# Tail of a three-stage image kernel: tiles on two banks, weight copies moved, work cut in halves

**Profiler page.** One profiled execution on the slowest core, in us unless ns is written; L12 is line 12 of the kernel. 1 busy time (PEld: TensorE's weight loads), 2 busy tenths in 40 slices (PEclk: granted clock), 3 DMA queues, 4 the chain that ended last, 5 costly groups with the idle time before them and its releaser, 6 DMA issues.

```text
span 1309.4 us, 50781 instructions
## 1 busy us (share of the span) xinstructions
PE 992.3 (76%) x22310; PEld 807.6 (62%) x22310; DVE 829.8 (63%) x1651; ACT 773.7 (59%) x1431; POOL 688.0 (53%) x652
## 2 busy tenths in 40 slices
PE   4577785868788766998778758997887767787784
PEld 3455564656556655887466546886465656556684
DVE  5766757685766855557658746557578657446254
ACT  2676665777577572667767554667577545245352
POOL 2564545565645485444855693436755766003274
PEclk9689797998799787999988878999898878798997
DMA  6702130132100222364110322652110320444513
GB/s 161 158 24 53 54 68 23 68 56 68 28 26 19 58 80 76 113 176 119 48 48 24 97 72 70 172 167 63 48 41 25 108 82 3 133 132 142 162 43 95
DMA packets 142733, 104.80 MB, mean 80 GB/s; under 512 B 43649, under 2 KB 125890, under 8 KB 142002
## 3 DMA queue, kind: packets, MB, share of 16 engines
q1 hardware_dynamic: 138194, 92.68, 26.1%
q0 software_dynamic: 4320, 8.86, 2.3%
HBM read 76.32 MB, written 25.19 MB: 78 GB/s over the span
## 4 chain that ended last, share of the span: by engine, by line
PE 50%; ACT 17%; DVE 16%; issue 8%; POOL 7%; DMA 2%; SPq 0%; DVEq 0%; POOLq 0%; ACTq 0%
PE ps L1011 13%; PE ps L995 10%; PE ps L1226 6%; ACT xsb L1374 6%; PE ps L1019 5%; PE ps L1238 4%; DVE asb L1715 4%; ACT asb L1392 2%; POOL ysb L868 2%; PE ps L951 2%; POOL picked L834 2%; DVE ysb L1706 2%; DVE region L1942 2%; DVE x_tok L1985 2%; ACT region L1464 2%
## 5 line engine op out<-in xcount | busy, mean ns | idle before, releaser
L868 POOL TENSOR_TENSOR ysb<-ysb,rw 128x576 f32<-128x576 f32 x300 | 336.5, 1143 | 345.5 <-DVE ysb L1706 345.3
L995 PE MATMUL ps<-xsb,ysb 64*64 64x96 f32 x11008 | 328.6, 270 | 121.4 <-DVE asb L1715 30.1
L995 PEld LDWEIGHTS ps<-xsb,ysb 64*64 64x64 f32 x11008 | 278.3, 149 | 181.9 <-issue 89.0
L1374 ACT ACTIVATE xsb<-xsb,pick 128x576 f32<-128x576 f32 (+1 forms) x480 | 336.7, 751 | 5.2
L1715 DVE COPY asb<-ps 128x960 f32<-128x960 f32 (+1 forms) x208 | 215.9, 1044 | 115.9 <-PE ps L1011 106.0
L857 POOL TENSOR_TENSOR ysb<-rw,count 128x576 f32<-128x576 f32 (+1 forms) x150 | 174.8, 1165 | 70.6 <-PE ps L995 70.0
L1011 PE MATMUL ps<-asb,vd 32*32 32x258 f32 x8192 | 185.0, 391 | 24.4 <-issue 13.0
L1383 ACT ACTIVATE osp<-ps 128x258 f32<-128x258 f32 x128 | 43.0, 444 | 249.2 <-PE ps L1011 249.2
L1011 PEld LDWEIGHTS ps<-asb,vd 32*32 32x32 f32 x8192 | 124.6, 103 | 74.2 <-issue 42.4
L1464 ACT ACTIVATE region<-ps,b_col 128x128 f32<-128x128 f32 x368 | 104.9, 369 | 103.3 <-PE ps L1226 103.1
L1692 DVE TENSOR_TENSOR xsb<-rw,ps 128x576 f32<-128x576 f32 (+1 forms) x150 | 108.0, 720 | 54.7 <-PE ps L995 53.8
(11 more groups left out here) (304 smaller groups left out, 1203.3 us busy)
## 6 DMA issues: line engine op xcount, KB each, us to landing
ring<-in_L_ffn_W SPq DMA_DIRECT2D x122, 256.0 KB, 3.4
vd<-group_values SPq DMA_DIRECT2D x128, 128.0 KB, 2.7
set_rows<-ring SPq DMA_DIRECT2D x4, 1376.0 KB, 6.6
rw<-set_rows SPq DMA_DIRECT2D x30, 172.0 KB, 3.3
group_values<-region SPq DMA_DIRECT2D x32, 128.0 KB, 3.5
asb<-in_L_ffn_W SPq DMA_DIRECT2D x16, 256.0 KB, 5.1
region<-sorted_rows SPq DMA_DIRECT2D x6, 512.0 KB, 5.2
expert_rows<-region SPq DMA_DIRECT2D x6, 512.0 KB, 5.0
```

The lines of the kernel that those rows point to most:

```text
L868: pl.tensor_tensor(ysb[:, ch % DEPTH, 0:sets, u, :], ysb[:, ch % DEPTH, 0:sets, NU - 1, :], rows_of(ig)[:, 2 + u, first:first + sets].rear ...
L995: last = pe.matmul(ps[64 * j:64 * j + 64, bank + i, NV * GRID * q:NV * GRID * (q + 1)], ysb[rows, ch % DEPTH, col, :, :].rearrange("p u y ...
L1374: act.activation(xsb[:, ch % DEPTH, 0:sets, v, :], xsb[:, ch % DEPTH, 0:sets, NV - 1, :], ACT.Relu, bias=pick[:, v:v + 1], scale=-1.0).the ...
```

**Old kernel.**

| what | value |
|---|---|
| median of three runs | 1312.51 us (1308.49 to 1313.44) |
| the profiled execution's own time | 1311.18 us |
| its span in the trace | 1309.4 us |
| mean granted clock of TensorE | 0.885 |
| busy TensorE matmul / VectorE / ScalarE / GpSimd | 76% / 63% / 59% / 53% |
| last projection of the convolution (L1019, 16 matmul records), start and length | 1124.81, 3.56 us |
| whole-image addition after it (L1724) | 1128.40, 1.22 us |
| first and second reciprocal (L1759, L1761) | 1141.44, 1.75 us and 1145.72, 1.74 us |
| first logits matmuls (L1121) | 1147.77 us |
| table load ahead of the first exponential (ACT L1455) | 1156.90, 1.28 us |
| end of the second maximum (L1772), start of the second exponential | 1159.04 and 1159.35 us |
| tiles 9 to 22 of the third image, first W1 matmul | 1198.80 to 1231.26 us |
| last of the 23 tile results of the third image copied (L1960) | 1233.32, 0.30 us |
| first W1 matmul of the last image | 1241.14 us |
| last read-back in SBUF | 1301.51 us |
| the 16 weighted additions of the last image (L1985) | 1301.51 to 1305.80 us |

**Computes.**

```python
x = x + conv(_gn(x))            # deformable sampling, 8 groups of 32 channels, 9 points; then out_w
t = x.reshape(4, 1024, 128)
# attention over slices: x_proj = ln(t) @ W_x.T + b_x, 8 heads of 32
temp    = 0.5 + clip(x_proj @ W_temp.T + b_temp, -0.4, 0.4)
weights = softmax((x_proj @ W_slice.T + b_slice - c0) / temp, axis=2)      # over the 1024 tokens
eid     = einsum('bhnc,bhng->bhgc', x_proj, weights) / (weights.sum(axis=2) + 1e-5)[..., None]
t = t + einsum('bhgc,bhng->bhnc', eid, weights).merge_heads() @ W_out.T + b_out
# mixture of experts on xn = ln(t): two of 8 experts for each token
logits = xn @ Wr + br
top_p, top_idx = top_k(softmax(logits), 2);  w = top_p / top_p.sum(-1)
xn2 = layernorm(xn)
y_e = gelu((xn2 * ln_g[e] + ln_b[e]) @ W1[e] + b1[e]) @ W2[e] + b2[e]      # W1 128x512, W2 512x128
t = t + w[0] * y_e(top_idx[0]) + w[1] * y_e(top_idx[1])
```

**Change tried.** All of it lies in the tail, behind the convolution of the last image. Tiles of the third image that run there use two banks for the hidden layer and two for the result in turn (5 and 6, 0 and 7 from tile 8 on; 6 and 3, 7, 2 and 1 among tiles 0 to 3), and each waits only for the last tile on its own bank. The first four weight copies of the last image move from slot 59, where they waited for all tiles of the third image, to behind the copies of results of tiles 18 to 21. The two reciprocals stand in one slot, the table of the exponential is loaded in slot 15 by a one-column activation, and two late tiles move one and three slots on. The last addition of the convolution and its statistics are done in halves of four token tiles, the first half after half of the projection. The read-back, the final additions and the final store are done in halves too.

```diff
--- before.py
+++ after.py
@@ -83,8 +83,8 @@
              23: ("diagonal",), 25: ("norms",), 26: ("bdE",), 28: ("add",), 29: ("stats1",),
              32: ("normalise1",), 34: ("stats2",), 36: ("top",), 38: ("normalise2",), 40: ("gates",), 43: ("rows",),
              44: ("columns0",), 45: ("b2",), 46: ("columns1",), 47: ("columns2",)}
-ACT_LAST = {**ACT_STEPS, 20: ("exp1",), 19: ("logits3", "exp0"), 21: ("e0",)}
-DVE_LAST = {**DVE_STEPS, 38: (), 41: ("normalise2",)}
+ACT_LAST = {**ACT_STEPS, 15: ("warm",), 20: ("exp1",), 19: ("logits3", "exp0"), 21: ("e0",)}
+DVE_LAST = {**DVE_STEPS, 12: ("recip0", "recip1"), 14: (), 38: (), 41: ("normalise2",)}
 WEIGHT_SLOT = 45
 SORT_SLOT, SORT_SLOTS = 44, 12
 ROW_SLOT = 56
@@ -98,10 +98,9 @@
 LATE = B - 2
 LATE_WIDE = 8
 LATE_LOADS = {1: (4,), 2: (5,), 3: (6,), 4: (7, 8, 9, 10, 11), 7: (12, 13), **{i: (i + 6,) for i in range(8, ROWS - 6)}}
-LATE_TILE_SLOTS = tuple(SLOTS + at for at in (2, 9, 10, 11, 16, 25, 26, 33) + tuple(range(40, 40 + ROWS + 1 - 8)))
-LATE_GELU_SLOTS = tuple(SLOTS + at for at in (2, 9, 10, 11, 23, 25, 28, 35) + tuple(range(40, 40 + ROWS + 1 - 8)))
+LATE_TILE_SLOTS = tuple(SLOTS + at for at in (2, 9, 10, 11, 16, 26, 29, 33) + tuple(range(40, 40 + ROWS + 1 - 8)))
+LATE_GELU_SLOTS = tuple(SLOTS + at for at in (2, 9, 10, 11, 23, 26, 29, 35) + tuple(range(40, 40 + ROWS + 1 - 8)))
 LATE_PICK_SLOT, LATE_ADD_SLOT, LATE_LAST_SLOT = SLOTS + 58, SLOTS + 74, SLOTS + 84
-TAIL_WEIGHT_SLOT = 59
 assert len(TILE_SLOTS) == ROWS + 1 and len(TURN_ROWS_SLOTS) == TURNS
 
 EVENTS = """
@@ -114,7 +113,7 @@
 rows_turned rows_copied values_stored rows_stored
 rows_even rows_odd values_even values_odd
 x_away x_within x_ready y_away y_within y_ready a_summed a_taken a_lifted out_summed out_copied
-projected conv_added
+projected half_projected half_added conv_added
 ln_chain ln_stats ln_std ln_recip tile_normalised tn_turned tnT_copied
 temps_summed scale_chain rtemp_ready bout_added logits_summed logits_biased logits_done
 max_chain max_done exp_done norm_chain scale_done e_turned e_copied diagonal_made slice_sums sums_copied
@@ -155,6 +154,15 @@
 def tile_slots(b):
 
     return LATE_TILE_SLOTS if b == LATE else TILE_SLOTS
+
+
+LATE_HIDDEN_BANKS = (6, 6, 3, 6, 6, 6, 6, 6) + (5, 6) * 8
+LATE_EXPERT_BANKS = (7, 2, 1, 7, 7, 7, 7, 7) + (0, 7) * 8
+
+
+def tiles_before(banks, i):
+
+    return max([j + 1 for j in range(i) if banks[j] == banks[i]], default=0)
 
 
 def gelu_of(b, slot):
@@ -393,6 +401,7 @@
         a_max = sb("a_max", [P, 2])
         a_nmax = sb("a_nmax", [P, 2])
         a_sum = sb("a_sum", [P, 2])
+        a_warm = sb("a_warm", [P, 1])
         a_rs = sb("a_rs", [P, 2])
         a_norm = sb("a_norm", [P, 2])
         a_rn = sb("a_rn", [P, 2])
@@ -448,10 +457,10 @@
             return 6 if b < B - 1 else (4, 2, 0)[use % 3]
 
         def hidden_bank(b, i):
-            return 6 if b < B - 1 else i % 4
+            return LATE_HIDDEN_BANKS[i] if b == LATE else 6 if b < LATE else i % 4
 
         def expert_bank(b, i):
-            return 7 if b < B - 1 else 4 + i % 2
+            return LATE_EXPERT_BANKS[i] if b == LATE else 7 if b < LATE else 4 + i % 2
 
         ring_loaded = (s.ring_0, s.ring_1, s.ring_2, s.ring_3)
         wide_loaded = (s.wide_0, s.wide_1, s.wide_2, s.wide_3)
@@ -625,10 +634,16 @@
 
                 sp.wait_ge(s.rows_scattered, 16 * ROWS)
                 sp.wait_ge(s.rows_added, TOP * NT * (B - 1))
-                for c in range(TOP):
-                    sp.dma_start(picked[:, c * NT:(c + 1) * NT, :],
-                                 token_dram.rearrange("(m p) c -> p m c", p=P)[:, c * NT:(c + 1) * NT, :])\
-                      .then_inc(choices_loaded[c], 16)
+                both = picked[:, :, :].rearrange("p (k t) c -> p k t c", k=TOP)
+                rows = token_dram[0:TOP * N, :].rearrange("(k t p) c -> p k t c", k=TOP, p=P)
+                for h in range(2):
+                    half = slice(h * NT // 2, (h + 1) * NT // 2)
+                    for c in range(TOP):
+                        sp.dma_start(both[:, c, half, :], rows[:, c, half, :]).then_inc(choices_loaded[h], 16)
+                for h in range(2):
+                    half = slice(h * NT // 2, (h + 1) * NT // 2)
+                    sp.wait_ge(s.rows_added, TOP * NT * (B - 1) + TOP * NT // 2 * (h + 1))
+                    sp.dma_start(out_d[B - 1][:, half, :], image(B - 1)[:, half, :]).then_inc(s.image_stored, 16)
 
             def load_weights(b, i):
 
@@ -696,9 +711,7 @@
                     for q in range(3):
                         if i == CHUNKS[q + 1] and b < B - 1:
                             store_rows_out(b, q)
-                    if i == ROWS and b == B - 1:
-                        load_choices()
-                if slot == (LATE_LAST_SLOT if b == LATE else LAST_SLOT):
+                if b < B - 1 and slot == (LATE_LAST_SLOT if b == LATE else LAST_SLOT):
                     store_image(b)
 
             def side(b, slot):
@@ -730,7 +743,8 @@
             load_experts()
             for slot in range(LAST_SLOT - TAIL_FIRST + 1):
                 side(B, slot)
-            sp.wait_ge(s.image_stored, 16 * B)
+            load_choices()
+            sp.wait_ge(s.image_stored, 16 * (B + 1))
 
         @block.gpsimd
         def _(pl):
@@ -1018,6 +1032,8 @@
                 for t in range(NT):
                     last = pe.matmul(pcol(project_bank(ig), t), osp[:, ig % 2, t // 4, t // 2 % 2, t % 2 * P:(t % 2 + 1) * P],
                                      outw[:, ig % G, :], start=True, stop=True)
+                    if ig == IMAGES_GROUPS - 1 and t == NT // 2 - 1:
+                        last.then_inc(s.half_projected, 1)
                 last.then_inc(s.projected, 1)
 
             def wait_for_prepared(b, step):
@@ -1117,6 +1133,9 @@
                         pe.wait_ge(s.logits_done, 4 * b + i)
                     elif i == 3:
                         pe.wait_ge(s.logits_done, 4 * b + 1)
+                    else:
+                        pe.wait_ge(s.hidden_ready, ROWS * LATE + 3)
+                        pe.wait_ge(s.expert_copied, ROWS * LATE + 1 + i)
                     bank = bank_of(b, 6 + i)
                     pe.matmul(ps[:, bank, :], wc[:, h * P:(h + 1) * P], tnT[:, c * 512:(c + 1) * 512],
                               start=True, stop=True)
@@ -1215,8 +1234,9 @@
                     loaded, fills = ring_done(b, i)
                     pe.wait_ge(loaded, 32 * fills)
                     pe.wait_ge(s.tiles_scaled, TURNS * (b + 1))
-                    if i:
-                        pe.wait_ge(s.hidden_ready, ROWS * b + i)
+                    free = tiles_before(LATE_HIDDEN_BANKS, i) if b == LATE else i
+                    if free:
+                        pe.wait_ge(s.hidden_ready, ROWS * b + free)
                 else:
                     pe.wait_ge(s.tail_weights_copied, i + 1)
                     pe.wait_ge(s.tiles_scaled, TURNS * b + i // 4 + 1)
@@ -1230,8 +1250,9 @@
             def finish(b, i):
                 pe.wait_ge(s.hidden_ready, ROWS * b + i + 1)
                 if b < B - 1:
-                    if i:
-                        pe.wait_ge(s.expert_copied, ROWS * b + i)
+                    free = tiles_before(LATE_EXPERT_BANKS, i) if b == LATE else i
+                    if free:
+                        pe.wait_ge(s.expert_copied, ROWS * b + free)
                 elif i >= 2:
                     pe.wait_ge(s.expert_copied, ROWS * b + i - 1)
                 for j in range(HJ):
@@ -1408,6 +1429,8 @@
                         act.wait_ge(s.expert_stored, 16 * 3 * b)
                     act.activation(own(b).eT[:, h, c * 512:(c + 1) * 512], ps[:, bank_of(b, 6 + i), :], ACT.Identity,
                                    bias=bslice_col[:, h:h + 1]).then_inc(s.logits_biased, 1)
+                elif step == "warm":
+                    act.activation(a_warm[:, :], eps_col[:, :], ACT.Exp)
                 elif step in ("exp0", "exp1"):
                     soften(b, int(step[-1]))
                 elif step in ("e0", "e1"):
@@ -1724,15 +1747,41 @@
                 dve.tensor_tensor(image(b), image(b), two(project_bank(ig)).rearrange("p (t c) -> p t c", t=NT), ALU.add)\
                    .then_inc(s.conv_added, 1)
 
+            def add_last_half(h):
+
+                t = B * NT - NT + h * NT // 2
+                dve.wait_ge(s.half_projected if h == 0 else s.projected, 1 if h == 0 else IMAGES_GROUPS)
+                dve.tensor_tensor(x_tok[:, t:t + NT // 2, :], x_tok[:, t:t + NT // 2, :],
+                                  ps[:, 4 + h, :].rearrange("p (t c) -> p t c", c=C), ALU.add)\
+                   .then_inc(s.half_added if h == 0 else s.conv_added, 1)
+
+            def last_stats(h):
+
+                if h == 0:
+                    dve.wait_ge(s.half_added, 1)
+                else:
+                    dve.wait_ge(s.conv_added, IMAGES_GROUPS)
+                own_wait(dve)
```

(49 more changed lines are left out.)

**Predicted.** The tail was taken as bound by chains of dependent work, not one busy engine. Gains of 7.7 + 2.4 + 3.4 + 2.5 = 16 us, less one for losses, gave 1297.5 us, between 1292.5 and 1303.5.

**After the run.** The kernel now needs 1.5% less time.

The changed kernel takes 1294.24 us, the median of four runs (1293.76 to 1296.12), against 1312.97 us for the kernel before (four runs). The ratio is 0.9849 with a 95% interval of 0.9819 to 0.9880: faster by 1.2 to 1.8%. The profiled execution took 1296.12 us, its span is 1294.4 us, TensorE's mean granted clock 0.891.

The account below looks back on a forecast made before the run.

Parts of the forecast that it names:

- losses between engines: Whole tail: one us taken off the summed gain of 16 us, giving 1297.5 us.
- The late tiles: Third image's tiles 10 to 22: twelve intervals from 2.46 to 1.78 us, 8.2 us, of which 7.7 us kept.
- The weight copies: Between third image's last tile and last image's first: about 5 us moved, 2.4 us of GpSimd's waiting given back.
- The front: From the last projection on: halves, reciprocals, early table load and moved tile together give 3.4 us.
- The halves of the addition and the statistics: Front: half of the addition (0.6) and of the statistics (0.83) go beside the projection, 1.4 us.
- the tile moved behind the statistics: Front: moving this tile behind the statistics gives 0.6 us.
- The reciprocals and those banks: Front: the reciprocals together let the logits start about 1.1 us earlier.
- the table load: Front: loading the table early gives 0.3 us, as the second maximum ends just ahead of the second exponential.
- The end: Read-back, final additions and last store: hidden additions and a half-size last store give 2.5 us.
- the first half's additions: End: 2.1 us of 4.3 hide under the second half of a read-back of 4.43 us.
- a last store of half the size: End: the last store is half as large, counted with the hidden additions in 2.5 us.
- The way to end slower: Tail: late weight loads and weight copies ahead of result copies fill both banks, gathers start later, about 1316 us; slower: 0.02.

**Why the prediction was right, and where its terms were off.**

The kernel became 18.7 us faster by the medians (1312.97 to 1294.24 us), and the tail behind the last projection 14.9 to 18.6 us shorter by two profiles of each kernel. The forecast was 1297.5 us, 15 us less: four parts that add up to 16, less one for losses between engines.

**The late tiles, main cause, right in mechanism and size.** The forecast said that the third image's tiles 10 to 22 stand in a chain of matmuls, GELU and matmuls on one bank, and go from 2.46 to 1.78 us each, 7.7 us in all. The stretch that holds them became 8.1 to 8.2 us shorter. With only this part added to the kernel before, the last result came 7.7 to 8.2 us earlier and the end 7.3 to 8.0 (8.2 and 8.0 between the two profiles in which the projection had much the same length); with only this part taken out of the changed kernel, the tiles went back to 2.45 us and the median from 1294.24 to 1300.85 us. The reason given for why it reaches the end is right too: GpSimd's gathers start when the last rows have landed, and from then on GpSimd's 39 gathers and scatters set the end. With the third image's additions moved so that TensorE and VectorE finished 7.6 us earlier, the last scatter still ended at 154.3 us, between the 153.6 and 156.7 of the changed kernel's two profiles.

**The weight copies: about right.** The forecast let 2.4 of their 5 us count, GpSimd's idle time ahead of its first scatter. From the first gather to the last scatter's end the change saved 2.6 to 4.1 us, and 3.4 to 4.8 came back when the copies alone were put back. The idle time was 2.1 to 2.4 us in the kernel before and is gone; the rest, 0.5 to 2.0 us, is that GpSimd's instructions grow and shrink with VectorE's work beside them, which the forecast took as fixed.

**The front: too small, 3.4 us forecast, 4.9 to 5.4 measured.** The front is the stretch from the last projection to the matmuls that rank the tokens; it is 4.9 us where the projection has the same length in both profiles. Two terms of the sum were mis-sized. The halves of the addition and the statistics were put at 1.4 us, from a profile in which the last projection took 3.56 us; that was one draw of the clock, the projection takes 2.05 us in 11 of the 14 profiles, and with the halves undone the statistics end 0.5 us later (1.2 us where the projection takes 3.68). The other was too small: for the tile moved behind the statistics only 0.6 us of order on VectorE was counted. The moved tiles also halve TensorE's idle time ahead of the router's transposes (3.02 to 1.36 us), its granted clock falls to the lower level only at the router's end and no longer ahead of it, and the router's 16 matmuls take 1.95 us in place of 3.58. With the two tiles back in their old slots they took 3.58 us again, and with the two tiles, the reciprocals, the table load and the banks of the early tiles put back together the ranks came 4.1 us later. The reciprocals and those banks gave 0.9 us (1.1 forecast), the table load about 0.2 (0.3 forecast).

**The end: too large, 2.5 us forecast, 1.0 to 1.4 measured.** The forecast had the first half's additions, 2.1 us, newly hidden under the read-back. They weren't: the read-back already came as two transfers with a semaphore each, and the first choice's additions ran while the second landed, all 16 in 4.29 us without a gap. What the halves bring is 0.8 us from a last store of half the size (the forecast left 0.4 for it) and 0.4 from a start of the additions 3.9 us in place of 4.3 after the first issue, less 0.2 for a gap between the halves. With this part put back the stretch was 13.5 us against 12.3 to 12.4.

**A loss that only the one us for losses held.** Between the last result and the first gather it is 3.5 us in the kernel before and 3.8 and 5.5 us in the changed one, with the same transfer in it: the last rows' store is issued 3.4 and 5.2 us ahead of the gather in the two profiles of the changed kernel. The stretch was between 3.5 and 5.5 us in all 14 profiles, also among kernels that differ only behind it, so it isn't shown that the change causes the loss. Why it varies stays open.

**The way to end slower** that the forecast named, about 1316 us (the late tiles' weight loads fall behind, and VectorE's weight copies hold up the copies of results), did not come: the DMA queues run at 295 GB/s from 1200 to 1210 us, TensorE is busy all of that time, and no wait for a weight load shows.

So the terms' errors partly cancelled: 1.5 to 2.0 us more than forecast at the front, 0.4 to 0.5 more at the tiles, 0.2 to 1.7 more at the copies, 1.1 to 1.5 less at the end, and 0.2 to 1.9 lost ahead of the gathers. That the sum came so near is in part luck: without the error at the end the miss would have been 1.1 to 1.5 us larger. The late tiles, half of the whole, were sized right.

**What to carry to other kernels.**

Look for repeated chains whose stages have one buffer each and give them two, but ask first which queue the saved time is handed to; here it was GpSimd's gathers, which passed it on because they began with the last result. Work moved into an idle stretch of TensorE can be worth more through the clock of what follows than through its own time, so check a profile's matmul lengths against a second profile before they go into a sum. A whole kernel that scatters by 1% can't rank parts worth 0.1%; stretches counted from a point that no edit touches can.

**What the runs showed of the hardware.**

VectorE and GpSimd were not independent. A gather or scatter issued by GpSimd takes 0.96 us, but when it begins while VectorE copies 128x1024 elements from SBUF to SBUF (0.69 us) it ends up to 0.88 us after that copy, 1.30 us long on average over 130 of them. One that has begun 0.18 to 0.50 us before the copy ends 0.12 us after it (50 of 50). An elementwise maximum of the same size, 1.23 us long with two inputs from SBUF, did the same and cost more (up to 1.76 us), while VectorE's scaling of tiles out of PSUM (1.36 us for four) lengthened none, nor did additions of 128x128 with two inputs from SBUF, about 0.3 us each (0.97 us on average over 21). With each copy in four pieces GpSimd's 39 instructions took 40.3 us in place of 41.6 to 43.0. The Trainium skill says why, in "SBUF — State Buffer", section "SBUF: two separate sides": VectorE and GpSimd share a port pair, held for a whole instruction by a fast copy from SBUF to SBUF or, against work of GpSimd that reads SBUF, by an operation with two SBUF inputs, and descriptors that GpSimd writes must wait during the fast copy. The traces agree for the copy, the maximum and the scaling, and in the length (0.12 us after the copy for those already under way); the additions with two SBUF inputs lengthened nothing, so for them the rule is not borne out, or they are too short to show it. No run here shows the port itself.

Splitting one read-back over SyncE's and ScalarE's queues gained nothing: 12.8 us from the last scatter to the end against 12.3 to 12.4 with four issues in a row on one queue, with the transfer at 313 and 340 GB/s in its two busiest microseconds; the first half's additions began 4.4 us after the first issue in place of 3.9. The Trainium skill, "DMA: Bandwidth & Descriptors", section "Issuing engines are not separate DMA queues", has it that such transfers end up on the same 16 DMA engines and only the time to issue is saved; the run agrees, and not even that was seen.

TensorE's granted clock fell from 2.4 to 1.2 GHz ahead of the router where 3.02 us without a matmul stood in front of the eight transposes before it: between 0.9 us before the transposes' start and 0.7 us behind their end. Where that idle time was 1.36 us it fell with the router's last matmul or up to 0.6 us behind it. It was so in every profile: the router's matmuls took 3.58 us in the five with the two late tiles at their old places and 1.95 us in the nine with the new ones.
